# The end of a fused recommendation kernel: the last tile's banks dealt out anew, its last folds on VectorE, and a first top layer computed block by block

## The chip, the core and the metric

The kernel runs on one core of one Trainium2 chip. The time is the device time of that core in microseconds (us). The engines are TensorE (PE, with its weight loads PEld), VectorE (DVE), ScalarE (ACT), GpSimd (POOL) and SyncE (SP), which issues most of the DMAs. Each engine runs its own instruction stream in order; semaphores join them.

## What is computed

For 1024 samples, 39 embedding tables are gathered into e (1024 x 39 x 16). Three layers of a compressed interaction network (CIN) follow, then a small network on top:

```python
def _cin_layer(X0, Xi, W, b):
    H = W.shape[0]
    F0_, Fi = (X0.shape[1], Xi.shape[1])
    Wr = W.reshape(H, F0_, Fi)
    return jnp.einsum('hjk,bjd,bkd->bhd', Wr, X0, Xi) + b[None, :, None]
...
for W, b in Ws:
    Xi = _cin_layer(X0, Xi, W, b)
    res.append(Xi.sum(axis=2))
z = jnp.concatenate(res, axis=1)
...
h = jnp.concatenate([z, dense_ctx], axis=1)
h = jnp.maximum(h @ W_top1 + b_top1, 0.0)
h = jnp.maximum(h @ W_top2 + b_top2, 0.0)
y = h @ W_top3
```

All of it is float32. The third CIN layer is needed only summed over d, so the kernel never forms it: it makes a "gram" for each sample, the sum over d of X2 times X0, and multiplies that by W2.

## The kernel before

A **tile** is 128 rows, 8 samples by 16 values of d; there are 128 tiles (`TILES`). Four tiles are a chunk (the unit of layer 0 and its DMAs), 16 tiles (128 samples) a batch tile (`TPB`), and there are 8 batch tiles.

*Layer 1, ten steps a tile.* `layer1_bank(n, s)` on TensorE multiplies the tile by the weights of 4 fields (3 in one step) with three matmuls, L410 to L412, into one of five PSUM banks `y`, the bank (10 n + s) mod 5. The bank is then scaled by the field's embedding value, sample by sample, and summed over fields. The steps in `ACT_STEPS` are scaled by ScalarE into `prods` (L580) and added up by GpSimd: three sums L321 and a fold L325 into `psum2`. The steps in `DVE_STEPS` are accumulated by VectorE into `acc` (L713, first ones L708 and L710). GpSimd's `finish_tile` then adds the two (L328, `total`) and folds once more (L333) into `x2t`, the tile's second-layer result.

*Gram.* `gram_tile(n)` (L421) needs `x2t` of the tile and runs two tiles later, at step 6, into PSUM bank `gr`. ScalarE copies it into `gram` (`read_gram`, L590) at step 7. The grams of the last two tiles come after the last bank.

*Top, once per batch tile.* All of it uses PSUM bank `tl`, one user after the other, through `tl_ready` and `tl_done`: the transpose of the 16 dense inputs (L428, copied to `dnT` by L596), the third CIN layer `layer2` as 13 pieces of 3 matmuls (L435), its copy with bias to `z2T` (L599), `top1` (L445 to L448: for each of four blocks of 128 outputs the parts of z0, of gram's row of z1, of z2 and of the dense inputs), four relus into `h1T` (L603), `top2` (L456, two halves), two relus (L608), `top3` (L463) and the copy to `y_sb` (L613), which SyncE stores. `tail_steps(k, after, s)` places these pieces among the steps of the next batch tile. For the last batch tile there is none: they run one after the other at the end.

The orders are written out by hand in three loops, one on each engine. Those that matter here:

```python
ACT_STEPS = (1, 4, 6, 9)
DENSE_AT = (1, 2)
...
            gram_tile(TILES - 2)
            gram_tile(TILES - 1)
            for after in range(TPB):
                for s in range(NB):
                    tail_steps(BT - 1, after, s)
```

Of the kernel before, what the change touches and what calls it, by code (L numbers as in the profile page):

```python
# [7 lines left out]
ALU = mybir.AluOpType  # L8
# [27 lines left out]
ACT_STEPS = (1, 4, 6, 9)  # L36
DVE_STEPS = tuple(s for s in range(NB) if s not in ACT_STEPS)
NA, ND1 = len(ACT_STEPS), len(DVE_STEPS)
Y_BANKS = 5
# [29 lines left out]

MACS_TO = [sum(fields(BANK_ORDER[s]) for s in DVE_STEPS[:n + 1]) for n in range(ND1)]  # L70
MACS = MACS_TO[-1]


def cin_tower(nc, dense_ctx, ids, tables, W_top1, b_top1, W_top2, b_top2, W_top3,
# [3 lines left out]
    with ctx:  # L78
# [51 lines left out]
        dn = sb("dn", [P, ND])  # L130
        dnT = sb("dnT", [ND, P])
        h1T = sb("h1T", [P, TOP1 // P, P])
        h2T = sb("h2T", [P, TOP2 // P, P])
# [40 lines left out]
        tl_done = sem("tl_done")  # L174
        y_free = sem("y_free")

        block = ctx.enter_context(nc.Block())
# [9 lines left out]
        def gram_use(n):  # L187

            return n + min(CHUNKS, (n + 2) // TPC + 2)

        def tl_use(k, n):
# [6 lines left out]
        def _(sp):  # L198
# [34 lines left out]
            def store_y(k):  # L233
                sp.wait_ge(tl_done, tl_use(k, TL_USES))
                sp.dma_start(out[k * P:(k + 1) * P, :].rearrange("b o -> o b"), y_sb[:, :]).then_inc(y_free, 16)
# [54 lines left out]
        def _(pool):  # L290
# [59 lines left out]
        def _(pe):  # L350
# [34 lines left out]
            def layer0(q, t):  # L385
                if t == 0:
# [4 lines left out]
                          start=(t == 0), stop=(t == T0 - 1)).then_inc(l0_mm, 1)  # L391

            def layer1_bank(n, s):
# [8 lines left out]
                if m >= 0 and was in DVE_STEPS:  # L402
                    pe.wait_ge(macs, m * MACS + MACS_TO[DVE_STEPS.index(was)])
                elif m >= 0:
                    pe.wait_ge(prods_ready, m * NA + ACT_STEPS.index(was) + 1)
                bank = y[(n * NB + s) % Y_BANKS]
                ready = yd_ready if s in DVE_STEPS else ya_ready
# [52 lines left out]
            def top3(k):  # L460
# [32 lines left out]
            for n in range(TILES):  # L493
                q, d = divmod(n, TPC)
                i, u = divmod(n, TPB)
                for s in range(NB):
# [8 lines left out]
                    if i >= 1:  # L505
                        tail_steps(i - 1, u, s)
                    layer1_bank(n, s)
            gram_tile(TILES - 2)
            gram_tile(TILES - 1)
            for after in range(TPB):  # L510
                for s in range(NB):
                    tail_steps(BT - 1, after, s)

        @block.scalar
        def _(act):
# [53 lines left out]
            def layer1_bank(n, s):  # L569
                q, d = divmod(n, TPC)  # L570
                e = ACT_STEPS.index(s)
                k = BANK_ORDER[s]
# [46 lines left out]
            for n in range(TILES):  # L619
                q, d = divmod(n, TPC)  # L620
                i, u = divmod(n, TPB)
                for s in range(NB):
# [9 lines left out]
                    if i >= 1:  # L632
                        tail_steps(i - 1, u, s)
                    if s in ACT_STEPS:
                        layer1_bank(n, s)
            read_gram(TILES - 2)
            read_gram(TILES - 1)
            for after in range(TPB):
                for s in range(NB + 2):
                    tail_steps(BT - 1, after, s)  # L640

        @block.vector
        def _(dve):
# [47 lines left out]
            def layer1_bank(n, s):  # L691
                q, d = divmod(n, TPC)
                e = DVE_STEPS.index(s)
                k = BANK_ORDER[s]
# [7 lines left out]
                for j in range(fields(k)):  # L702
                    m = MACS_TO[e] - fields(k) + j
                    a = acc[:, n % 2, m % 2, :]
# [15 lines left out]
            for n in range(TILES):  # L720
                q, d = divmod(n, TPC)
                for s in range(NB):
# [4 lines left out]
                    if at == S_XL and q + 1 < CHUNKS:  # L727
                        split_x1(q + 1)
                    if s in DVE_STEPS:
                        layer1_bank(n, s)  # L730


# [20 lines left out]
```

## Time and profile before

| | us |
|---|---|
| median of 3 runs | 1375.97 (1375.07 to 1376.07) |
| the profiled execution | 1375.65 |
| its span in the profile | 1373.9 |
| TensorE busy in the span | 1313.0 |
| VectorE, ScalarE, GpSimd busy | 1022.7, 754.1, 1078.7 |
| last bank's matmuls done, about | 1344.7 |
| last relu of the top, start of its third layer | 1371.5 |

The times in the profile count from the start of the span. The span covers the instructions of the profiled execution; 1.75 us of its own time lie around it.

### The profile page before, as it was taken

The page shows a single profiled execution, that of the slowest core. Times are in us where ns is not written, and L with a number is a line of the kernel's source. Part 1 is how long each engine was busy: PE and PEld are TensorE (multiplying, and loading weights), DVE is VectorE, ACT ScalarE, POOL GpSimd, SP SyncE. Part 2 cuts the span into 40 slices and gives each one's busy share as a digit, 9 for nine tenths or more (in the row PEclk, how much of TensorE's full clock was granted, in tenths as well). Part 3 has the DMA queues.
Part 4 walks back from the last instruction along what each step waited for, and adds up shares of the span by engine and source line. Part 5 has one row for each costly group of instructions (what it writes and reads, how often), then busy time and mean ns, then how long its engine had stood idle before and what let it go on. Part 6 is the DMA issues. An engine that isn't in the chain of part 4 may idle for free.

```text
span 1373.9 us, 21764 instructions
## 1 busy us (share of the span) xinstructions
PE 1313.0 (96%) x5941; PEld 1013.0 (74%) x5941; DVE 1022.7 (74%) x3266; ACT 754.1 (55%) x2593; POOL 1078.7 (79%) x1090
## 2 busy tenths in 40 slices
PE   2499999999999999999999999999999999999997
PEld 2367677877778777787778777787777877787786
DVE  2178798768887688768877688776887868876881
ACT  2155565456655466546655556555665556655672
POOL 7678888887888878888788878888788886654672
PEclk9699999999999999999999999999999999999999
DMA  9431311113111131213202131111312122021000
GB/s 267 87 110 49 62 59 49 49 38 79 52 53 46 30 79 45 67 52 49 61 25 73 45 78 49 58 41 29 79 53 66 45 25 84 30 71 43 1 1 1
DMA packets 119818, 78.26 MB, mean 57 GB/s; under 512 B 83192, under 2 KB 88832, under 8 KB 119440
## 3 DMA queue, kind: packets, MB, share of 16 engines
q1 hardware_dynamic: 109712, 74.30, 19.4%
q0 software_dynamic: 9984, 2.58, 2.0%
q8 instruction: 47, 0.77, 0.2%
q14 instruction: 75, 0.61, 0.1%
HBM read 72.97 MB, written 3.87 MB: 56 GB/s over the span
## 4 chain that ended last, share of the span: by engine, by line
PE 86%; POOL 7%; DVE 3%; issue 2%; ACT 1%; DMA 1%; SPq 0%; POOLq 0%; DVEq 0%; ACTq 0%
PE y L410 19%; PE y L412 19%; PE y L411 19%; PE l L390 13%; PE tl L435 5%; PE gr L421 5%; POOL e_land L304 5%; DVE acc L713 2%; PE gr L381 1%; POOL psum L321 1%; PE tl L456 1%; PE tl L448 1%; PE tl L445 1%; POOL total L328 1%; POOL psum L325 1%
## 5 line engine op out<-in xcount | busy, mean ns | idle before, releaser
L580 ACT ACTIVATE prods<-y,e_sc 128x128 f32<-128x128 f32 x2048 | 583.5, 372 | 532.1 <-PE y L412 400.0
L713 DVE SCALAR_TENSOR_TENSOR acc<-y,e_sc,acc 128x128 f32<-128x128 f32 x2688 | 738.3, 341 | 183.8 <-PE y L412 181.7
L410 PE MATMUL y<-w1hi,x1hi 128*128 128x512 f32 (+1 forms) x1280 | 594.5, 464 | 6.2 <-DVE acc L713 4.1
L412 PE MATMUL y<-w1hi,x1lo 128*128 128x512 f32 (+1 forms) x1280 | 494.6, 386 | 0.0
L411 PE MATMUL y<-w1lo,x1hi 128*128 128x512 f32 (+1 forms) x1280 | 494.5, 386 | 0.0
L321 POOL TENSOR_TENSOR psum<-psum,prods 128x512 f32<-128x512 f32 x256 | 349.2, 1364 | 126.7 <-ACT prods L580 102.7
L304 POOL DMA_INDIRECT e_land<-in_tbl,ids_sb x312 | 304.9, 977 | 88.6 <-issue 63.8
L410 PEld LDWEIGHTS y<-w1hi,x1hi 128*128 128x128 f32 x1280 | 240.9, 188 | 94.5 <-issue 22.0
L411 PEld LDWEIGHTS y<-w1lo,x1hi 128*128 128x128 f32 x1280 | 241.3, 189 | 76.2 <-issue 35.9
L412 PEld LDWEIGHTS y<-w1hi,x1lo 128*128 128x128 f32 x1280 | 240.2, 188 | 49.0
L390 PE MATMUL l<-pairs,w0t 117*128 117x512 f32 x448 | 230.6, 598 | 0.2 <-DVE pairs L677 0.2
L677 DVE TENSOR_TENSOR pairs<-x0a,x0s 117x512 f32<-117x512 f32 x224 | 201.2, 898 | 21.6 <-DMA x0s<-x_scratch 20.1
L321 POOL TENSOR_TENSOR psum<-prods 128x512 f32<-128x512 f32 x128 | 166.8, 1303 | 29.8 <-ACT prods L580 29.6
L328 POOL TENSOR_TENSOR total<-psum,acc 128x256 f32<-128x256 f32 x128 | 102.8, 803 | 10.0
L708 DVE SCALAR_TENSOR_TENSOR acc<-y,e_sc,b1rep 128x128 f32<-128x128 f32 x128 | 44.2, 345 | 80.2 <-POOL total L328 54.6
L325 POOL TENSOR_TENSOR psum<-psum 128x256 f32<-128x256 f32 x128 | 97.5, 762 | 4.7
L390 PEld LDWEIGHTS l<-pairs,w0t 117*128 117x128 f32 x448 | 85.3, 191 | 20.2 <-issue 3.8
L421 PE MATMUL gr<-diag,x2t 128*128 128x320 f32 x256 | 91.0, 437 | 5.8 <-POOL x2t L333 4.2
L435 PEld LDWEIGHTS tl<-gram,w2T 128*128 128x128 f32 x624 | 84.5, 194 | 13.3 <-issue 5.1
L559 ACT ACTIVATE diag<-e_sc,mask 128x156 f32<-128x156 f32 x256 | 88.3, 435 | 0.0
L435 PE MATMUL tl<-gram,w2T 128*128 128x128 f32 x624 | 86.2, 278 | 0.5 <-ACT dnT L596 0.5
L421 PEld LDWEIGHTS gr<-diag,x2t 128*128 128x128 f32 x256 | 47.7, 189 | 43.6 <-issue 33.1
(57 smaller groups left out, 520.6 us busy)
## 6 DMA issues: line engine op xcount, KB each, us to landing
x0s<-x_scratch SPq DMA_DIRECT2D x224, 234.0 KB
x0a<-x_scratch SPq DMA_DIRECT2D x32, 234.0 KB
e_land<-in_tbl,ids_sb POOLq DMA_INDIRECT x312, 2.4
gram<-in_L_rec_W SPq DMA_DIRECT2D x2, 2496.0 KB, 12.0
x_scratch<-e_land SPq DMA_DIRECT2D x32, 104.0 KB, 3.9
w2T<-in_L_rec_W SPq DMA_DIRECT2D x2, 760.5 KB, 7.9
wt<-in_W_top SPq DMA_DIRECT2D x1, 768.0 KB
w2T<-in_L_rec_W SPq DMA_DIRECT2D x2, 370.5 KB, 7.8
```

Source lines behind the costliest of these rows:

```text
L304: pool.indirect_dma_start(out=e_land[:, f, :], out_offset=None, in_=tables[f], in_offset=bass.IndirectOffsetOnAxis(ap=ids_sb[:, f:f + 1], ...
L321: pool.tensor_tensor(psum4[:, :], left, prods[:, e + 1, :], ALU.add).then_inc(prods_added, 1)
L328: pool.tensor_tensor(total[:, :], psum2[:, :], acc[:, n % 2, :, :].rearrange("p m h -> p (m h)"), ALU.add).then_inc(folded, 1)
L390: pe.matmul(l0[:, :], lhsT=w0t[:, t, :], rhs=pairs[:, m % P_SLOTS, :], start=(t == 0), stop=(t == T0 - 1)).then_inc(l0_mm, 1)
L410: pe.matmul(bank[:, 0:w], lhsT=hi, rhs=w1hi[:, cols], start=True, stop=False)
L411: pe.matmul(bank[:, 0:w], lhsT=hi, rhs=w1lo[:, cols], start=False, stop=False)
L412: pe.matmul(bank[:, 0:w], lhsT=lo, rhs=w1hi[:, cols], start=False, stop=True).then_inc(ready, 1)
L421: pe.matmul(gr[:, 0:TB * JX], lhsT=x2t[:, n % X2_SLOTS, :], rhs=diag[:, q % 2, d, :, :].rearrange("p b j -> p (b j)"), start=True, stop=Tr ...
L435: ins = pe.matmul(tl[:, 0:P], lhsT=w2T[:, j, :], rhs=gram[k % 2][:, j, :], start=(j == 0), stop=(j == F - 1))
L580: ins = act.activation(prods[:, e, j * H:(j + 1) * H], bank[:, j * H:(j + 1) * H], ACT.Copy, scale=e_sc[:, q % 2, d, k * JB + j:k * JB + j ...
L677: dve.tensor_tensor(pairs[:, m % P_SLOTS, :], x0a[:, q % 2, :], x0s[0:PR, t, :], ALU.mult)\
L713: ins = dve.scalar_tensor_tensor(a, yj, x, a, ALU.mult, ALU.add)
```

## The change

It touches only the end of the program.

- In the last tile ScalarE takes steps 0, 2, 4 and 6 and VectorE the others.
- GpSimd stops after the fold L325 of the last tile; the two adds that make `x2t` are done by VectorE.
- The dense inputs of the last batch tile are transposed and copied at step 5 of tile 124.
- The gram of tile 126 runs ahead of the last bank.
- The first top layer of the last batch tile has a PSUM bank for each block: the parts of z0 and of the dense inputs run ahead of the last gram, the parts of z1 ahead of the third CIN layer, the parts of z2 behind it.
- Each block's relu starts when the block is done, two on ScalarE and two on VectorE. The second top layer has a bank for each half, one relu on each engine.
- Ten semaphores and one SBUF tensor are new. The helpers `act_steps(n)`, `dve_steps(n)` and `macs_to(n)` give the former constants tile by tile, and `bank_read(n, s)` holds TensorE's old wait for a bank's reader.

```diff
 ACT_STEPS = (1, 4, 6, 9)
-DVE_STEPS = tuple(s for s in range(NB) if s not in ACT_STEPS)
-NA, ND1 = len(ACT_STEPS), len(DVE_STEPS)
+LAST_ACT_STEPS = (0, 2, 4, 6)
...
+LAST = BT - 1
+LAST_DENSE_AT = (12, 5)
...
+        def last_bank(m):
+            return y[(TILES * NB - Y_BANKS + m) % Y_BANKS]
...
                 wait(pool, prods_added, (n + 1) * (NA - 1))
                 pool.tensor_tensor(psum2[:, :], psum4[:, 0:2 * H], psum4[:, 2 * H:4 * H], ALU.add).then_inc(folded, 1)
+                if n == TILES - 1:
+                    return
                 wait(pool, folded, 2 * n + 1)
...
+            def last_top1_start():
+                pe.wait_ge(x1_split, 2 * CHUNKS)
+                pe.wait_ge(tl_done, tl_use(LAST, 1))
+                for m in range(TOP1 // P):
+                    cols = slice(m * P, (m + 1) * P)
+                    bank_read(TILES - 1, NB - Y_BANKS + m)
+                    pe.matmul(last_bank(m)[:, 0:P], lhsT=wt1[:, 0, cols], rhs=z0T[:, LAST % 2, :], start=True, stop=False)
+                    pe.matmul(last_bank(m)[:, 0:P], lhsT=wt1d[:, cols], rhs=dnT[:, :], start=False, stop=False)
+            def last_tail():
+                pe.wait_ge(gr_read, gram_use(TILES - 1) + 1)
+                for m in range(TOP1 // P):
+                    pe.matmul(last_bank(m)[:, 0:P], lhsT=wt1[:, 1, m * P:(m + 1) * P], rhs=gram[LAST % 2][:, F, :],
+                              start=False, stop=False)
+                for n in range(F // 3):
+                    layer2(LAST, n)
+                pe.wait_ge(last_z2, 1)
+                for m in range(TOP1 // P):
+                    pe.matmul(last_bank(m)[:, 0:P], lhsT=wt1[:, 2, m * P:(m + 1) * P], rhs=z2T[:, :],
+                              start=False, stop=True).then_inc(last_top1, 1)
+                bank_read(TILES - 1, NB - 1)
+                pe.wait_ge(last_h1_act, 2)
+                pe.wait_ge(last_h1_dve, 2)
+                for m, bank in enumerate((last_bank(Y_BANKS - 1), tl)):
+                    for t in range(TOP1 // P):
+                        ins = pe.matmul(bank[:, 0:P], lhsT=wt2[:, t, m * P:(m + 1) * P], rhs=h1T[:, t, :],
+                                        start=(t == 0), stop=(t == TOP1 // P - 1))
+                    ins.then_inc(last_top2, 1)
+                pe.wait_ge(last_h2_act, 1)
+                pe.wait_ge(last_h2_dve, 1)
+                for t in range(TOP2 // P):
+                    ins = pe.matmul(gr[0:1, 0:P], lhsT=wt3[:, t:t + 1], rhs=h2T[:, t, :],
+                                    start=(t == 0), stop=(t == TOP2 // P - 1))
+                ins.then_inc(last_top3, 1)
...
                         tail_steps(i - 1, u, s)
+                    if i == LAST and (u, s) == LAST_DENSE_AT:
+                        dense_transpose(LAST)
+                    if n == TILES - 1 and s == NB - 1:
+                        gram_tile(n - 1)
                     layer1_bank(n, s)
-            gram_tile(TILES - 2)
+            last_top1_start()
             gram_tile(TILES - 1)
-            for after in range(TPB):
-                for s in range(NB):
-                    tail_steps(BT - 1, after, s)
...
                         tail_steps(i - 1, u, s)
-                    if s in ACT_STEPS:
+                    if i == LAST and (u, s - 1) == LAST_DENSE_AT:
+                        act.wait_ge(tl_ready, tl_use(LAST, 1))
+                        act.activation(dnT[:, :], tl[0:ND, 0:P], ACT.Copy).then_inc(tl_done, 1)
+                    if s in act_steps(n):
                         layer1_bank(n, s)
             read_gram(TILES - 2)
             read_gram(TILES - 1)
-            for after in range(TPB):
-                for s in range(NB + 2):
-                    tail_steps(BT - 1, after, s)
+            act.wait_ge(tl_ready, tl_use(LAST, 2))
+            act.activation(z2T[:, :], tl[:, 0:P], ACT.Identity, bias=b2sum[:, :]).then_inc(last_z2, 1)
+            for m in range(2):
+                act.wait_ge(last_top1, m + 1)
+                act.activation(h1T[:, m, :], last_bank(m)[:, 0:P], ACT.Relu, bias=bt1x[:, m:m + 1]).then_inc(last_h1_act, 1)
+            act.wait_ge(last_top2, 1)
+            act.activation(h2T[:, 0, :], last_bank(Y_BANKS - 1)[:, 0:P], ACT.Relu, bias=bt2[:, 0:1]).then_inc(last_h2_act, 1)
+            act.wait_ge(last_top3, 1)
+            act.wait_ge(y_free, (LAST + 1) * 16)
+            act.activation(y_sb[:, :], gr[0:1, 0:P], ACT.Copy).then_inc(last_y, 1)
...
+            dve.wait_ge(folded, 2 * TILES - 1)
+            dve.wait_ge(macs, TILES * MACS)
+            dve.tensor_tensor(last_total[:, :], psum2[:, :], acc[:, (TILES - 1) % 2, :, :].rearrange("p m h -> p (m h)"),
+                              ALU.add).then_inc(last_summed, 1)
+            dve.wait_ge(last_summed, 1)
+            dve.wait_ge(gr_ready, gram_use(TILES - 1 - X2_SLOTS) + 1)
+            dve.tensor_tensor(x2t[:, (TILES - 1) % X2_SLOTS, :], last_total[:, 0:H], last_total[:, H:2 * H], ALU.add)\
+                .then_inc(x2_ready, 1)
+            for m in range(2, TOP1 // P):
+                dve.wait_ge(last_top1, m + 1)
+                dve.tensor_scalar(h1T[:, m, :], last_bank(m)[:, 0:P], bt1x[:, m:m + 1], 0.0, ALU.add, ALU.max)\
+                    .then_inc(last_h1_dve, 1)
+            dve.wait_ge(last_top2, 2)
+            dve.tensor_scalar(h2T[:, 1, :], tl[:, 0:P], bt2[:, 1:2], 0.0, ALU.add, ALU.max).then_inc(last_h2_dve, 1)
```

TensorE, from the last bank to the start of the third CIN layer. The rows are as the program orders them: matmuls, out<-operands and output shape, with the semaphores waited for; `y4` is the last bank, `gr` the gram's. Before:

```order
L410 MATMUL y4<-w1hi,x1hi 128x512 [waits prods_ready]
L411 MATMUL y4<-w1lo,x1hi 128x512
L412 MATMUL y4<-w1hi,x1lo 128x512
L421 MATMUL gr<-diag,x2t 128x320 [waits gr_read,diag_made,x2_ready] x2
L428 MATMUL tl<-ident,dn 16x128 [waits tl_done,dense_loaded]
L435 MATMUL tl<-gram1,w2T 128x128 [waits gr_read,tl_done]
```

After the change:

```order
L460 MATMUL gr<-diag,x2t 128x320 [waits gr_read,diag_made,x2_ready]
L449 MATMUL y4<-w1hi,x1hi 128x512 [waits prods_ready]
L450 MATMUL y4<-w1lo,x1hi 128x512
L451 MATMUL y4<-w1hi,x1lo 128x512
L513 MATMUL y0<-z0T,wt1 128x128 [waits macs,tl_done,x1_split]
L514 MATMUL y0<-dnT,wt1d 128x128
L513 MATMUL y1<-z0T,wt1 128x128 [waits prods_ready]
L514 MATMUL y1<-dnT,wt1d 128x128
L513 MATMUL y2<-z0T,wt1 128x128 [waits macs]
L514 MATMUL y2<-dnT,wt1d 128x128
L513 MATMUL y3<-z0T,wt1 128x128 [waits macs]
L514 MATMUL y3<-dnT,wt1d 128x128
```

The transpose of the dense inputs (L428) is gone from here, one gram stands ahead of the last bank, and four pairs of parts stand ahead of the last gram, four more parts behind it.

TensorE, from the third CIN layer to the end. Before (the block of L445 to L448 comes four times, one shown):

```order
L435 MATMUL tl<-gram1,w2T 128x128 x38
L445 MATMUL tl<-z0T,wt1 128x128 [waits tl_done,x1_split]
L446 MATMUL tl<-gram1,wt1 128x128
L447 MATMUL tl<-z2T,wt1 128x128
L448 MATMUL tl<-dnT,wt1d 128x128
L456 MATMUL tl<-h1T,wt2 128x128 [waits tl_done]
L456 MATMUL tl<-h1T,wt2 128x128 x7
L463 MATMUL tl<-h2T,wt3 1x128 [waits tl_done]
L463 MATMUL tl<-h2T,wt3 1x128
```

After:

```order
L474 MATMUL tl<-gram1,w2T 128x128 x38
L525 MATMUL y0<-z2T,wt1 128x128 [waits last_z2]
L525 MATMUL y1<-z2T,wt1 128x128
L525 MATMUL y2<-z2T,wt1 128x128
L525 MATMUL y3<-z2T,wt1 128x128
L532 MATMUL y4<-h1T,wt2 128x128 [waits last_h1_dve,last_h1_act,macs]
L532 MATMUL y4<-h1T,wt2 128x128 x3
L532 MATMUL tl<-h1T,wt2 128x128 x4
L538 MATMUL gr<-h2T,wt3 1x128 [waits last_h2_dve,last_h2_act]
L538 MATMUL gr<-h2T,wt3 1x128
```

Sixteen matmuls stood between the third CIN layer and the second top layer; four are left, and the waits are for two engines.

ScalarE, from step 6 of the last tile to the end. Before:

```order
L580 ACTIVATE prods<-y1,e_sc 128x128 [waits prods_added,ya_ready]
L580 ACTIVATE prods<-y1,e_sc 128x128 x3
L590 ACTIVATE gram1<-gr 128x40x8 [waits gr_ready]
L580 ACTIVATE prods<-y4,e_sc 128x128 [waits prods_added,ya_ready]
L580 ACTIVATE prods<-y4,e_sc 128x128 x3
L590 ACTIVATE gram1<-gr 128x40x8 [waits gr_ready] x2
L596 ACTIVATE dnT<-tl 16x128 [waits tl_ready]
L599 ACTIVATE z2T<-tl,b2sum 128x128 [waits tl_ready]
L603 ACTIVATE h1T<-tl,bt1x 128x128 [waits tl_ready]
L603 ACTIVATE h1T<-tl,bt1x 128x128 x3
L608 ACTIVATE h2T<-tl,bt2 128x128 [waits tl_ready]
```

After:

```order
L657 ACTIVATE prods<-y1,e_sc 128x128 [waits prods_added,ya_ready]
L657 ACTIVATE prods<-y1,e_sc 128x128 x3
L667 ACTIVATE gram1<-gr 128x40x8 [waits gr_ready] x3
L719 ACTIVATE z2T<-tl,b2sum 128x128 [waits tl_ready]
L722 ACTIVATE h1T<-y0,bt1x 128x128 [waits last_top1]
L722 ACTIVATE h1T<-y1,bt1x 128x128 [waits last_top1]
L724 ACTIVATE h2T<-y4,bt2 128x128 [waits last_top2]
L727 ACTIVATE y_sb<-gr 1x128 [waits y_free,last_top3]
```

The products of a last bank (`y4`) are gone from behind the gram's copy, three gram copies follow each other, and half of the relus have left.

## Rows read from the trace of the kernel before

**Rows 1.** The page: the span, and TensorE's busy time.

```profile
span 1373.9 us, 21764 instructions
...
PE 1313.0 (96%) x5941; PEld 1013.0 (74%) x5941; DVE 1022.7 (74%) x3266; ACT 754.1 (55%) x2593; POOL 1078.7 (79%) x1090
```

**Rows 2.** Chain of waits: start, us, what; x2 is two passes.

```profile
1341.39 0.54 PE gr L421 x2
...
1344.72 1.15 ACT prods L580 x4
...
1345.93 1.26 POOL psum L321
...
1347.27 0.72 POOL psum L325
...
1349.38 1.45 PE gr L421 x2
...
1350.85 0.44 ACT gram L590
...
1351.49 10.32 PE tl L435 x78
...
1364.94 0.42 PE tl L445 x2
1365.36 0.22 PE tl L446 x2
...
1365.81 0.41 PE tl L448 x2
...
1367.54 1.15 ACT h1T L603 x4
...
1368.73 2.07 PE tl L456 x16
...
1371.50 0.61 PE tl L463 x4
```

**Rows 3.** Stretches of the end: start and end, us, busy by engine, PEclk, DMA, GB/s.

```profile
1346.00:1347.50 1.50, 0.00 (x0) 0.00 (x0) 0.00 (x0) 0.18 (x1) 1.42 (x2) 1.00 0.00 0
1347.50:1349.38 1.88, 0.00 (x1) 0.00 (x1) 0.00 (x0) 0.00 (x0) 1.67 (x3) 0.50 0.00 0
1349.38:1354.30 4.92, 4.46 (x16) 3.45 (x17) 0.00 (x0) 0.58 (x2) 0.00 (x0) 0.50 0.00 0
1354.30:1361.80 7.50, 7.49 (x67) 7.30 (x66) 0.00 (x0) 0.00 (x0) 0.00 (x0) 1.00 0.01 2
```

**Rows 4.** Timeline, TensorE: the last gram, and the idle time ahead of it.

```profile
1349.38 1.44 PE L421 MATMUL gr<-diag,x2t 128*128 128x320 f32 x2 [4.16 <-POOL x2t L333]
```

**Rows 5.** Timeline, TensorE, around an earlier transpose: start, us.

```profile
233.15 0.40 PE L412 MATMUL y<-w1hi,x1lo 128*128 128x512 f32 x1
...
233.73 0.39 PE L411 MATMUL y<-w1lo,x1hi 128*128 128x512 f32 x1
```

**Rows 6.** Timelines of TensorE, ScalarE, VectorE and GpSimd in the last tile.

```profile
1341.23 0.70 PE L421 MATMUL gr<-diag,x2t 128*128 128x320 f32 x2
...
1342.66 1.14 ACT L580 ACTIVATE prods<-y,e_sc 128x128 f32<-128x128 f32 x4 [0.79 <-PE y L412]
1343.68 0.46 ACT L590 ACTIVATE gram<-gr 128x320 f32<-128x320 f32 x1
...
1343.36 2.16 DVE L713 SCALAR_TENSOR_TENSOR acc<-y,e_sc,acc 128x128 f32<-128x128 f32 x8 [0.80 <-PE y L412]
...
1342.11 1.29 POOL L321 TENSOR_TENSOR psum<-prods 128x512 f32<-128x512 f32 x1
```

**Rows 7.** Single lines of VectorE: ns min/median/max, first and last start.

```profile
L656 DVE TENSOR_TENSOR x0s<-w2T x19: 223/226/228, 15.7 to 18.2; 128x39 f32<-128x39 f32 x19
...
L677 DVE TENSOR_TENSOR pairs<-x0a,x0s x224: 671/697/1745, 61.9 to 1303.4; 117x512 f32<-117x512 f32 x112
...
L710 DVE TENSOR_SCALAR acc<-y,e_sc x128: 331/340/347, 74.3 to 1338.5; 128x128 f32<-128x128 f32 x128
```

More of the change, by code:

```diff
@@ L36 @@
 ACT_STEPS = (1, 4, 6, 9)
-DVE_STEPS = tuple(s for s in range(NB) if s not in ACT_STEPS)
-NA, ND1 = len(ACT_STEPS), len(DVE_STEPS)
+LAST_ACT_STEPS = (0, 2, 4, 6)
+NA, ND1 = len(ACT_STEPS), NB - len(ACT_STEPS)
 Y_BANKS = 5
@@ L67, in fields, with act_steps, dve_steps, macs_to @@
     return min(JB, F - JB * k)
-MACS_TO = [sum(fields(BANK_ORDER[s]) for s in DVE_STEPS[:n + 1]) for n in range(ND1)]
-MACS = MACS_TO[-1]
+def act_steps(n):
+    return ACT_STEPS if n < TILES - 1 else LAST_ACT_STEPS
+def dve_steps(n):
+    return [s for s in range(NB) if s not in act_steps(n)]
+def macs_to(n):
+    return [sum(fields(BANK_ORDER[s]) for s in dve_steps(n)[:e + 1]) for e in range(ND1)]
+MACS = macs_to(0)[-1]
+LAST = BT - 1
+LAST_DENSE_AT = (12, 5)
 def cin_tower(nc, dense_ctx, ids, tables, W_top1, b_top1, W_top2, b_top2, W_top3,
@@ L131, in cin_tower @@
         dnT = sb("dnT", [ND, P])
+        last_total = sb("last_total", [P, 2 * H])
         h1T = sb("h1T", [P, TOP1 // P, P])
@@ L175, in cin_tower @@
         y_free = sem("y_free")
+        last_summed = sem("last_summed")
+        last_z2 = sem("last_z2")
+        last_top1 = sem("last_top1")
+        last_h1_act = sem("last_h1_act")
+        last_h1_dve = sem("last_h1_dve")
+        last_top2 = sem("last_top2")
+        last_h2_act = sem("last_h2_act")
+        last_h2_dve = sem("last_h2_dve")
+        last_top3 = sem("last_top3")
+        last_y = sem("last_y")
         block = ctx.enter_context(nc.Block())
@@ L233, in store_y @@
             def store_y(k):
-                sp.wait_ge(tl_done, tl_use(k, TL_USES))
+                if k == LAST:
+                    sp.wait_ge(last_y, 1)
+                else:
+                    sp.wait_ge(tl_done, tl_use(k, TL_USES))
                 sp.dma_start(out[k * P:(k + 1) * P, :].rearrange("b o -> o b"), y_sb[:, :]).then_inc(y_free, 16)
@@ L391, in layer0, with bank_read @@
                           start=(t == 0), stop=(t == T0 - 1)).then_inc(l0_mm, 1)
+            def bank_read(n, s):
+                if s in act_steps(n):
+                    pe.wait_ge(prods_ready, n * NA + act_steps(n).index(s) + 1)
+                else:
+                    pe.wait_ge(macs, n * MACS + macs_to(n)[dve_steps(n).index(s)])
             def layer1_bank(n, s):
@@ L401, in layer1_bank @@
                 m, was = divmod(n * NB + s - Y_BANKS, NB)
[L402 to L405, printed above, removed]
+                if m >= 0:
+                    bank_read(m, was)
                 bank = y[(n * NB + s) % Y_BANKS]
-                ready = yd_ready if s in DVE_STEPS else ya_ready
+                ready = ya_ready if s in act_steps(n) else yd_ready
                 hi = x1hi[:, q % 2, d * P:(d + 1) * P]
@@ L570, in layer1_bank @@
                 q, d = divmod(n, TPC)
-                e = ACT_STEPS.index(s)
+                e = act_steps(n).index(s)
                 k = BANK_ORDER[s]
@@ L633, in _ @@
                         tail_steps(i - 1, u, s)
-                    if s in ACT_STEPS:
+                    if i == LAST and (u, s - 1) == LAST_DENSE_AT:
+                        act.wait_ge(tl_ready, tl_use(LAST, 1))
+                        act.activation(dnT[:, :], tl[0:ND, 0:P], ACT.Copy).then_inc(tl_done, 1)
+                    if s in act_steps(n):
                         layer1_bank(n, s)
@@ L692, in layer1_bank @@
                 q, d = divmod(n, TPC)
-                e = DVE_STEPS.index(s)
+                e = dve_steps(n).index(s)
                 k = BANK_ORDER[s]
@@ L702, in layer1_bank @@
                 for j in range(fields(k)):
-                    m = MACS_TO[e] - fields(k) + j
+                    m = macs_to(n)[e] - fields(k) + j
                     a = acc[:, n % 2, m % 2, :]
@@ L728, in _ @@
                         split_x1(q + 1)
-                    if s in DVE_STEPS:
+                    if s in dve_steps(n):
                         layer1_bank(n, s)
+            dve.wait_ge(folded, 2 * TILES - 1)
[12 more added lines that the diff above has]
+            dve.tensor_scalar(h2T[:, 1, :], tl[:, 0:P], bt2[:, 1:2], 0.0, ALU.add, ALU.max).then_inc(last_h2_dve, 1)
 def kernel(**inputs):
```

1 line of the change is left out of this document (added).

## The prediction

> **What bounds the kernel now.** I read the page first. The span is 1373.9 us and TensorE is busy for 1313.0 us of it, 96% [rows 1]. So for almost the whole run only TensorE's own work counts, and the change leaves that work alone up to the last tiles. Every term below therefore lies in the last 30 us, and I read the other views there only.
>
> The chain of waits, from the last bank's products on, shows what follows what [rows 2]: ScalarE's products of the last bank (1344.72), the last GpSimd sum (1345.93), its three folds (from 1347.27), the last gram matmul (1349.38), its copy (1350.85), the 39 matmuls of the third CIN layer (1351.49 to 1361.81), z2T (from 1361.8), the first top layer (to 1367.5), its four relus (1367.54), the second top layer (1368.73), and the third (1371.50). No two of these overlap. The cut into stretches adds what the chain hides [rows 3]: TensorE does nothing until 1349.38; it had been idle for 4.16 us [rows 4]. Its granted clock is 1.00 (2.4 GHz) until 1347.5, 0.50 (1.2 GHz) from there to about 1354.3, and 1.00 again for the rest. So the gram matmul and about 2.8 us of the third layer ran at half the clock.
>
> **The order of work around the last tile.** ScalarE multiplies steps 1, 4, 6, 9 of a tile; in the last tile it will take 0, 2, 4, 6. The last three banks (7, 8, 9) then all go to VectorE. I follow the three engines from the rows of that tile.
>
> *TensorE, dense part.* The transpose of the dense inputs moves from the end into tile 124. There TensorE is the bound, so it shifts everything. In an earlier batch tile the same transpose stretched the distance from L412 to L411, around it, to 0.58 us (233.15 to 233.73) [rows 5], where two steps of 0.23 are normal: 0.12 us. The ends are 0 and its whole 0.27. ScalarE's copy of it lies in ScalarE's slack (it waited 0.79 us before the products at 1342.66 [rows 6]). Its load was long since made, since SyncE issues it ahead of chunk 28. All later times get +0.12.
>
> *TensorE, gram of tile 126 ahead of the last bank.* It needs ScalarE to have read the gram of 125, and that read stands behind the products of step 6 in ScalarE's order, now as before: it ended at 1343.68+0.46 = 1344.14 [rows 6], now 1344.26. The last bank's slot would begin at 1343.96, so TensorE waits 0.3 us, then the gram takes 0.54 (its slice of the chain in the stream [rows 2]) and 0.1 for a weight load that nothing hides. Products of the last bank could start at 1344.72; on VectorE they can now from 1344.72+0.12+0.3+0.54+0.1 = 1345.8, and TensorE's own stream is free at about 1345.6. Behind the wait stand the last bank's three matmuls; VectorE is who wants them.
>
> *VectorE.* Eight multiply-adds took 2.16 us from 1343.36 [rows 6], so 0.26 apart. Banks 7 and 8 end at 1345.64, hence bank 9, ready at 1345.8, costs it only 0.16 of waiting. Four more end at 1345.8+3x0.26+0.34 = 1346.9.
>
> *GpSimd.* It was free for tile 127 at 1342.11 [rows 6]. The products of steps 0 and 2 are ready by then, those of 4 at about 1342.2, and those of 6 at 1343.9. Three sums back to back at 1.35 apart (1.26 to 1.30 each) run from 1342.25 to 1346.3, and the one fold left to it takes 0.72 [rows 2]: 1347.1. This, not VectorE, ends last. Before, it ended at 1347.99.
>
> *The two folds on VectorE.* No row has a 128x256 or 128x128 add of two SBUF tensors on VectorE. The rows around it are 223 ns for 39 columns and 671 ns (least) for 512 [rows 7]; by the line between them 0.43 and 0.31. The ends are 0.22 and 0.70 each. Taken: x2 ready at 1347.15+0.43+0.05+0.31 = 1347.9; with the ends 1347.6 to 1348.6.
>
> *TensorE, parts without z2 ahead.* Behind the last bank it now runs four pairs: a z0 part (128 rows of weights) and a dense part (16 rows). Of the old blocks a z0 part behind a dense part cost 0.42 and a dense part 0.41, against 0.22 for a part behind one of its own height [rows 2]. Four pairs: 0.22+0.41 for the first, 3x0.83 for the others, 3.1 us. From 1345.6 that is 1348.7 to 1348.8, later than x2 at any of its ends. So the last gram waits for TensorE, not for VectorE, and the folds' price costs nothing; it would if they took over 1.6 us together.
>
> A rule of the Trainium skill speaks against this placing: TensorEngine Tiling (Array Packing), Key Properties, says that a change of the array's tiling mode drains the engine. By it all seven changes of height are paid, and the trace agrees (0.42 against 0.22); if they were free, 8x0.22 = 1.8 us, the gram would start with x2 at 1347.9 and the whole would end 0.9 us sooner.
>
> *Gram, copy, third layer.* TensorE has no gap now, so the clock should stay at 1.00. The gram cost 1.45 at 0.50 [rows 2]; at full clock two passes last 0.70 [rows 6], with the load 0.8. It ends at 1349.6, ScalarE's copy 0.44 later, TensorE goes on at 1350.1. There are new in the way: four gram parts (0.33+3x0.22 = 1.0), which stood in the first top layer. The third layer starts at 1351.1, 0.4 before the old 1351.49. It took 10.32 with about 2.8 us at half clock; at full clock 1.4 less, 8.9. Check: 67 records in 7.5 us of full clock [rows 3] are 0.112 a pass, 78 passes 8.7, and 0.2 for the last to leave. z2 is ready at 1360.0 instead of 1361.8: 1.8 gained.
>
> *First top layer.* From ScalarE's start on z2T to the end of the relus it took 1361.8 to 1368.73, 6.9. Now: 0.5 for z2T and the hand-over (kept), 0.46 until block 0 has left the array, the others 0.22 apart, block 3 at +1.12. ScalarE relus 0 and 1, VectorE 2 and 3 (340 ns for a bank slice with one scalar column [rows 7]); the last begins at +1.2 and ends at +1.55, with the signal +1.6. That is 0.5+1.6 = 2.1, so 4.8 gained, and the second top layer starts at 1362.1.
>
> *Second top layer.* 2.07 of matmuls and 0.7 of relus on the chain (1368.73 to 1371.50 [rows 2]). ScalarE does half 0 under half 1's matmuls; only one VectorE relu is left: 2.07+0.34+0.06 = 2.47, 0.3 gained. The third layer and the store are as before.
>
> **Sum.** 1.8+4.8+0.3 = 6.9 us, of which about 1.4 is the clock in the third layer. The profiled execution took 1375.65 us (1.75 us outside its span); it becomes 1368.7. It stands 0.3 under the median of the three runs, so the forecast is 1375.97 - 6.9 = **1369.0 us**, -0.5%. A measurement of this kernel can tell about 0.2% (2.75 us) from no change.
>
> **Rivals.**
> 1. *The clock falls all the same.* For: it fell only 2.3 us after TensorE had stopped, and the new stretch from 1345.6 holds thin matmuls of 16 rows, hand-overs and a wait of 0.5. Against: it stayed at 1.00 from 1361.8 on through the same thin parts and two pauses of about 1.2 us. If a stretch as long as before (6.8 us) runs at 0.50, half of it less its waits comes back, about 3 us: 1372.0. The Trainium skill, TensorE: Matmul & The Clock Gate, Part 1, says that half rate is the default and activity releases it, which would be this case's rule; the trace so far has activity enough everywhere but in the gap of 4.2 us.
> 2. *The pairs are cheaper or not the bound.* The gram then starts with x2 at 1347.9: 0.9 better, 1368.1. Against: all the changes of height in the old blocks were paid.
> 3. *The end isn't shortened as it says.* The new waits (h1 from two engines, bank by bank) would cost as much as the relus they share. For 4.2 of the 6.9 us to vanish each of the nine new hand-overs would have to take 0.5 instead of the 0.04 of the chain. Time: 1373.2 or more, no measurable change.
> 4. *Slower: the clock falls at the pairs and stays low to the end.* Then each pass costs 0.223 instead of 0.112: 16 passes of the pairs +1.8, gram +0.7, gram parts +0.9, third layer +8.7, z2 parts +0.9, second layer +1.8, third +0.4, together +15: 1384. It decides from 6.9 us, some 62 passes at half clock. Against: in the trace the clock came back under the third layer's own matmuls, 4.9 us after they and the gram began.
>
> **How the numbers follow.** Forecast 0.72 (own range 1368.2 to 1370.0: the transpose, the waits and relus each within 0.3), rival 1 0.12, rival 2 0.10, rival 3 0.04, rival 4 0.02. Forecast, rivals 1 and 2 are all faster: 0.94. Same 0.04, slower 0.02. The range 1367.6 to 1371.5 takes in the forecast, rival 2 with spread, and the milder half of rival 1, in which less than the whole 6.8 us is slow.
>
> **What would show it.** In the changed profile: the granted clock 1.00 from 1345 to the end; GpSimd's last fold near 1347.1; two VectorE adds done before 1348.6; TensorE busy without a gap until the last gram, which starts near 1348.8 and is released by its own queue; the third layer starting near 1351.1 and lasting 8.9; top relus on two engines at once; second top layer starting 6.6 us earlier than before. I am wrong if the third layer lasts over 10 us (clock), if the last gram waits for VectorE, or if the distance from z2T to the second top layer is over 3 us.

## The result, and the profile after

The median of six runs is 1369.99 us (1368.56 to 1372.16), against 1375.52 us (1374.44 to 1376.82) in six runs of the kernel before: a ratio of 0.996, 95% interval 0.995 to 0.9971. That is 5.5 us less, where 6.9 was forecast, and 1.0 us above the forecast of 1369.0; it lies in the stated range of 1367.6 to 1371.5. Two more series of five runs gave 1369.69 and 1369.83, ratio 0.9955 each (0.9941 to 0.9968), 6.3 and 6.5 us under the kernel before in the same series (1375.96 and 1376.29). The profiled execution took 1370.72 us.

The page of the changed kernel:

```profile
span 1369.0 us, 21766 instructions
...
PE 1312.0 (96%) x5941; PEld 1012.6 (74%) x5941; DVE 1026.3 (75%) x3271; ACT 754.8 (55%) x2590; POOL 1078.2 (79%) x1088
```

TensorE lost 1.0 us of busy time, the span 4.9; so most of the gain is waiting time that is gone. The chain of waits of the changed kernel, with columns as in [rows 2]:

```profile
1345.90 0.22 PE y L513 x2
1346.12 0.41 PE y L514 x2
1346.54 0.42 PE y L513 x2
...
1349.03 0.75 PE gr L460 x2
...
1349.81 0.45 ACT gram L667
...
1350.30 1.86 PE y L519 x8
1352.15 9.65 PE tl L474 x78
...
1361.83 0.38 ACT z2T L719
...
1362.25 0.95 PE y L525 x6
...
1363.22 0.62 DVE h1T L828 x2
...
1363.98 1.13 PE y L532 x8
1365.11 0.91 PE tl L532 x8
...
1366.04 0.36 DVE h2T L831
1366.40 0.14 issue
1366.54 0.61 PE gr L538 x4
```

The last gram begins at 1349.03 against 1349.38, but ends at 1349.78 against 1350.83. The third CIN layer (L474) runs from 1352.15 to 1361.80: it ends where it ended before. In absolute times the whole gain of this execution lies behind it: the second top layer starts at 1363.98 against 1368.73, the third at 1366.54 against 1371.50. And the third layer took 9.65 us instead of the 8.9 forecast, the four gram parts ahead of it 1.86 instead of 1.0. The stretches say why (columns as in [rows 3]):

```profile
1346.00:1350.00 4.00, 3.77 (x18) 2.36 (x16) 1.78 (x6) 0.20 (x1) 1.13 (x2) 1.00 0.00 0
1350.00:1352.00 2.00, 1.70 (x9) 1.71 (x10) 0.00 (x0) 0.24 (x1) 0.00 (x0) 0.64 0.04 8
1352.00:1354.00 2.00, 2.00 (x11) 2.00 (x11) 0.00 (x0) 0.00 (x0) 0.00 (x0) 0.50 0.00 0
1354.00:1356.00 2.00, 2.00 (x20) 2.00 (x19) 0.00 (x0) 0.00 (x0) 0.00 (x0) 1.00 0.00 0
```

The granted clock fell to 0.50 at about 1350.6 and came back at 1354.0, 3.4 us later. In the kernel before it was at 0.50 for 6.8 us [rows 3]. I call such a stretch at 0.50 near the end a **fall**.

The body of the program and its end can be told apart, since the third matmul of step 8 of the last tile stands in every version ahead of all that moved on TensorE, but for the transpose of the dense inputs. From its start to the start of the copy of y the kernel before took 28.52 us (1343.61 to 1372.13) and the changed one 23.41 (1343.76 to 1367.17). I call this **the end** below. The body scatters by more than a microsecond between profiles (that matmul starts anywhere from 1342.8 to 1344.7 in those of this study), the end only by its clock.

### The profile page after: what moved, and what is told of

It reads as the page before. It is cut to its first block, busy times and chain, and to the rows that moved or that the text cites. A ratio compares the mean times of both kernels' runs of the same rounds, so it can differ in the third digit from the quotient of the medians.

```text
span 1369.0 us, 21766 instructions
## 1 busy us (share of the span) xinstructions
PE 1312.0 (96%) x5941; PEld 1012.6 (74%) x5941; DVE 1026.3 (75%) x3271; ACT 754.8 (55%) x2590; POOL 1078.2 (79%) x1088
## 4 chain that ended last, share of the span: by engine, by line
PE 86%; POOL 7%; DVE 3%; issue 2%; ACT 1%; DMA 1%; SPq 0%; POOLq 0%; DVEq 0%; ACTq 0%
PE y L449 19%; PE y L451 19%; PE y L450 19%; PE l L425 13%; PE tl L474 5%; PE gr L460 5%; POOL e_land L337 5%; DVE acc L800 2%; PE gr L416 1%; POOL psum L354 1%; PE tl L495 1%; PE tl L487 1%; PE tl L484 1%; POOL total L363 1%; POOL psum L358 1%
## 5 line engine op out<-in xcount | busy, mean ns | idle before, releaser
L451 PE MATMUL y<-w1hi,x1lo 128*128 128x512 f32 (+1 forms) x1280 | 494.8, 387 | 0.0
L450 PE MATMUL y<-w1lo,x1hi 128*128 128x512 f32 (+1 forms) x1280 | 494.6, 386 | 0.0
L450 PEld LDWEIGHTS y<-w1lo,x1hi 128*128 128x128 f32 x1280 | 241.4, 189 | 76.2 <-issue 35.8
L451 PEld LDWEIGHTS y<-w1hi,x1lo 128*128 128x128 f32 x1280 | 240.2, 188 | 48.8
L474 PEld LDWEIGHTS tl<-gram,w2T 128*128 128x128 f32 x624 | 84.2, 193 | 12.2 <-issue 5.1
L474 PE MATMUL tl<-gram,w2T 128*128 128x128 f32 x624 | 85.8, 277 | 0.0
```

The source lines that it names most:

```text
L474: ins = pe.matmul(tl[:, 0:P], lhsT=w2T[:, j, :], rhs=gram[k % 2][:, j, :], start=(j == 0), stop=(j == F - 1))
```

## The experiments

**The changed kernel again, twice** (no edit).

> The changed kernel once more, in five rounds, to see its levels. Its six runs so far lie at 1368.6 to 1369.3 and at 1370.7 to 1372.2, and its profiled run (1370.7) had the clock at half rate for about 3.4 us from 1350.7 on. Theory (the clock falls in some executions and not in others): runs without the fall at about 1369.0, as predicted, runs with it 1.7 us later, so two groups, and a mean granted clock over the span of 0.990 in the quick ones against 0.989 and less in the late ones. Rival (ordinary scatter): the times vary as much and the clock doesn't go with them.

Measured: 1369.69 us, five runs. This profile had no fall. Its chain, then its stretches:

```profile
1350.89 1.16 PE y L519 x8
1352.05 8.72 PE tl L474 x78
...
1360.80 0.38 ACT z2T L719
```

```profile
1350.00:1352.00 2.00, 1.47 (x11) 1.11 (x10) 0.00 (x0) 0.44 (x1) 0.00 (x0) 1.00 0.00 0
1352.00:1354.00 2.00, 2.00 (x20) 2.00 (x19) 0.00 (x0) 0.00 (x0) 0.00 (x0) 1.00 0.04 8
```

The gram parts take 1.16 and the third layer 8.72 us, at a clock of 1.00 throughout, and the end is 21.78 us, 1.63 shorter than 23.41. So one program has two ends.

> The changed kernel in the same call, as the measure for the other three. 1369.7, in two groups about 1.7 us apart if the fall of the clock comes in some executions only; its profile shows one or the other: third CIN layer 8.72 us (no fall) or over 9.4 us (fall).

Measured: 1369.83 us; its profile had a fall from about 1350.7 to 1354.1, third layer 9.73, end 23.40. So two of three profiles of this program have the fall, and their ends agree to 0.01. The other runs have only their time and a mean granted clock over the span. Over all 16 the seven with a clock of 0.990 average 1369.15 us, the nine with less 1370.60: the time goes with the clock, as the first theory has it and plain scatter does not. That the nine are nine falls is an estimate. Every profile also has a clock of 0.50 for some 27 us or more within its first 70 us. In the profile of the last version below it is 3.4 us more than in the others, and the mean is 0.989 though the end has no fall.

The kernel before varies in the same way: of its 44 runs beside the later series the 26 with a clock of 0.988 or 0.989 average 1375.3, the 18 with 0.984 to 0.986 average 1377.3. Its profile (0.988) is of the first kind; there is none of the second.

**Two changes of height instead of eight** (the prediction counted seven, without the one at the gram).

```diff
                     pe.matmul(last_bank(m)[:, 0:P], lhsT=wt1[:, 0, cols], rhs=z0T[:, LAST % 2, :], start=True, stop=False)
-                    pe.matmul(last_bank(m)[:, 0:P], lhsT=wt1d[:, cols], rhs=dnT[:, :], start=False, stop=False)
+                for m in range(TOP1 // P):
+                    pe.matmul(last_bank(m)[:, 0:P], lhsT=wt1d[:, m * P:(m + 1) * P], rhs=dnT[:, :], start=False, stop=False)
```

> The early parts in another order: the four z0 parts first, then the four dense parts (16 rows of weights), so that the height of the weights changes twice instead of eight times. Theory: six changes at 0.2 us are saved, 1.2 us; x2 of the last tile was ready at 1347.99, so the last gram starts at about 1348.0 instead of 1348.96 and the end comes 0.9 us sooner than in the changed kernel, about 1369.1 against 1370.0. If the thin stretch is what lets the clock fall, it is now shorter (2.1 instead of 3.1 us), and the fall should be rarer: up to 1.7 us more. Rival (height doesn't matter, the parts cost 0.4 because they are single): same time as the changed kernel.

Measured: 1367.54 us (1367.05 to 1368.04), ratio 0.994 (0.9926 to 0.9954); end 20.87, no fall. TensorE's timeline:

```profile
1344.76 1.05 PE L513 MATMUL y<-z0T,wt 128*128 128x128 f32 x8
1345.74 1.15 PE L515 MATMUL y<-dnT,wt1d 16*128 16x128 f32 x8
1347.06 0.81 PE L460 MATMUL gr<-diag,x2t 128*128 128x320 f32 x2 [0.17 <-DVE x2t L825]
```

The eight small parts take 2.3 us up to the gram instead of 3.2, and the gram now waits 0.17 us for x2. The end is 0.91 us shorter at the same clock, and the six changes of height saved cost about 0.2 us each, as the rows said, until x2 is the bound. The new order also takes consecutive parts to different banks; that isn't what saves, since in the kernel before two parts of one height into the same bank follow each other in 0.22 us [rows 2]. That its times are 2.1 us better than the changed kernel's and lie close together agrees with rarer falls, but five runs don't show it.

**Work in the gap behind the gram.**

```diff
             gram_tile(TILES - 1)
+            for _ in range(2):
+                pe.matmul(tl[:, :], lhsT=x1hi[:, 1, 384:512], rhs=w1hi[:, 0:512], start=True, stop=True)
             last_tail()
```

> Adds two matmuls of 128x512 in the layer 1 format, whose result nobody reads, between the last gram and its copy's wait, where TensorE idled for 0.53 us. Theory A (that idle time lets the clock fall): the clock stays at full rate in the third CIN layer, 1.7 us sooner in the runs that had the fall. Theory B (the 3.2 us of small parts ahead of it are the cause): the clock falls as before, time the same or 0.1 us later.

Measured: 1369.22 us (1368.57 to 1370.43), end 21.78 without a fall. Its profile and four of its five runs had a clock of 0.990, one had 0.988. The changed kernel has 0.990 in seven of 16 runs, so this is inconclusive: the filler costs nothing, and whether it made the fall rarer would need more runs.

**The early parts behind the gram.**

```diff
+            gram_tile(TILES - 1)
             last_top1_start()
-            gram_tile(TILES - 1)
             last_tail()
```

> The z0 and dense parts stand behind the last gram instead of ahead of it, so TensorE waits for x2 with nothing to do and the parts fall partly under ScalarE's copy of the gram. Forecast by the rows of the changed profile: gram starts at 1348.0 (x2), 1.0 sooner; its copy ends at 1349.3; the pairs run from 1348.6 to 1351.9, so the gram parts start at 1351.9 instead of 1350.3: 1.6 us later than the changed kernel. TensorE then idles for about 2.0 us before the gram instead of working on the parts. Theory B (small parts do it): the clock falls as in the changed kernel. If idle time does it: it falls earlier, near 1348, and costs as much or more. Total 1371.5 to 1373.

Measured: 1374.89 us (11 runs), 1.9 above the top of what was expected, ratio 0.9991 (0.9982 to 1.0); end 27.92: nearly all that the change had gained is gone. Stretches and chain:

```profile
1345.00:1347.00 2.00, 0.01 (x1) 0.00 (x0) 1.76 (x6) 0.00 (x0) 1.22 (x2) 1.00 0.00 0
...
1349.00:1354.00 5.00, 5.00 (x15) 3.43 (x15) 0.00 (x0) 0.04 (x1) 0.00 (x0) 0.50 0.00 0
...
1356.00:1358.00 2.00, 2.00 (x15) 2.00 (x14) 0.00 (x0) 0.00 (x0) 0.00 (x0) 0.68 0.00 0
```

```profile
1349.72 0.72 PE y L513 x2
```

TensorE idled for 2.13 us ahead of the gram at 1347.14. The clock fell at about 1347.0, before the last gram or any small part had run, so here nothing but the idle time stands ahead of the fall. It came back at about 1357.3, some 10 us later; a part of 16 rows at 0.50 cost 0.72 instead of 0.41, and all eight fell into it. I had put the loss at what the changed kernel pays; the clock did not return under these parts, and did 3.2 us after the gram parts (full height) had begun.

**All parts late, and the same with the gap filled.** The first kernel takes the early parts and the gram parts away and does all four parts block by block behind z2T:

```diff
                 pe.wait_ge(last_z2, 1)
                 for m in range(TOP1 // P):
+                    cols = slice(m * P, (m + 1) * P)
+                    pe.matmul(last_bank(m)[:, 0:P], lhsT=wt1[:, 0, cols], rhs=z0T[:, LAST % 2, :], start=True, stop=False)
+                    pe.matmul(last_bank(m)[:, 0:P], lhsT=wt1[:, 1, cols], rhs=gram[LAST % 2][:, F, :], start=False, stop=False)
+                    pe.matmul(last_bank(m)[:, 0:P], lhsT=wt1d[:, cols], rhs=dnT[:, :], start=False, stop=False)
```

The second adds to it:

```diff
             last_top1_start()
+            for _ in range(9):
+                pe.matmul(tl[:, :], lhsT=x1hi[:, 1, 384:512], rhs=w1hi[:, 0:512], start=True, stop=True)
             gram_tile(TILES - 1)
```

(The first has the gram ahead of the waits in `last_top1_start`, which are over by then.)

> The changed kernel with all parts of the first top layer behind z2, block after block in four banks; no part ahead. By the rows: the last gram starts with x2, 1.0 us sooner, and the third CIN layer another 0.9 us sooner for the missing gram parts; the blocks cost 1.28 each instead of 0.22 (+4.2). Without the clock 2.3 us later than the changed kernel. But TensorE then idles for 2.1 us ahead of the last gram. If the clock falls as it did with the pairs behind the gram (there from 1347.0), the gram and part of the third layer run at half rate: up to 2.5 us more. So 2.3 us (clock up) to 4.8 us (clock down) later; the parts ahead are then the largest part of the gain.

> The kernel with all parts of the first top layer late, and nine matmuls of 128x512 in the layer 1 format, whose result nobody reads, in the 2.1 us in which TensorE waited for x2. They take 9x0.23 = 2.05 us, so the gram starts as before or 0.1 later, and the program does the same useful work on the same path. Theory (it is the thin or idle stretch ahead of the last gram that lets the clock fall): the clock stays at full rate through the third CIN layer, which takes 8.7 us instead of 11.7, and the kernel comes 2.5 to 3 us sooner than without the nine: about 1371. Rival (the clock falls by something else at the end, the waits behind the gram say): third layer as long as without them, time the same.

Measured: 1373.96 us (10 runs, ratio 0.9985, 0.9976 to 0.9995) without, 1371.59 (6 runs of another series, ratio 0.9968, 0.9956 to 0.998) with the nine; ends 27.22 and 24.24. The idle time, the third layer in the chain, and a stretch of it, without:

```profile
1348.32 0.87 PE L460 MATMUL gr<-diag,x2t 128*128 128x320 f32 x2 [2.12 <-DVE x2t L822]
```

```profile
1350.02 11.70 PE tl L474 x78
```

```profile
1350.00:1355.00 5.00, 4.98 (x23) 5.00 (x24) 0.00 (x0) 0.00 (x0) 0.00 (x0) 0.50 0.00 0
```

and with them:

```profile
1345.52 2.33 PE L587 MATMUL tl<-w1hi,x1hi 128*128 128x512 f32 x9
```

```profile
1349.20 8.96 PE tl L474 x78
```

```profile
1350.00:1355.00 5.00, 5.00 (x47) 5.00 (x47) 0.00 (x0) 0.00 (x0) 0.00 (x0) 1.00 0.01 3
```

With nine useless matmuls in a gap of 2.12 us the gram starts 2.56 us after the last bank's third matmul instead of 2.52, and yet the end is 3.0 us shorter. The clock is at 0.50 for 6.8 us without them (about 1349.0 to 1355.8), and at 1.00 throughout with them. The runs agree with the two profiles: nine of the ten without the filler have a mean clock of 0.989 or less, one of the six with it. This shows that what TensorE does ahead of the last gram bears on the clock of what follows. It doesn't settle it in each execution: the tenth run without the filler has a clock of 0.990 and took 1370.80 us. Between the two ends without a fall, 24.24 and 21.78, lie the parts themselves: 2.5 us.

**Banks, folds and relus, one at a time.** The bank deal undone:

```diff
-LAST_ACT_STEPS = (0, 2, 4, 6)
+LAST_ACT_STEPS = (1, 4, 6, 9)
```

> The changed kernel with ScalarE's banks of the last tile as before (steps 1, 4, 6, 9); all else as changed. Theory (the bank deal shortens the way to x2): ScalarE's products of the last bank end 1.15 us after it is ready, GpSimd's third sum and fold follow (1.3 and 0.75) and the two VectorE adds (0.8), so the last gram starts about 4.2 us after the last bank's matmuls, against 3.2 us in the changed kernel, where TensorE's own early parts end it: 1.0 us later. TensorE has then a gap of 0.9 us. Rival (the early parts alone set the start): no change at all.

Measured: 1371.71 us (10 runs), ratio 0.9968 (0.9959 to 0.9978). Chain:

```profile
1345.06 1.15 ACT prods L657 x4
...
1346.27 1.26 POOL psum L354
...
1349.17 0.82 PE gr L460 x2
```

The last gram starts 4.55 us after the last bank's third matmul, against 3.45: 1.1 us. The end is 24.25, with a fall; 0.84 over the changed kernel's with one. The medians lie further apart, 1.7 to 2.0 us. TensorE here idles for 1.02 us ahead of the gram, and none of the ten runs has a mean clock of 0.990, where seven of the changed kernel's 16 have: this agrees with more frequent falls, but rests on the mean clock and one profile.

The folds on GpSimd (with VectorE's two adds and their waits taken out):

```diff
-                if n == TILES - 1:
-                    return
```

> The changed kernel with the last two folds on GpSimd again. They take 0.72 and 0.45 with 0.08 between, so x2 is ready at 1348.55 by the times of the changed profile, 0.56 later than with VectorE, but still ahead of the last gram's start at 1348.96. Theory: TensorE's early parts hide it, the time from the last bank to the end stays within 0.1 us. Rival: the folds are on the path, 0.6 us later.

Measured: 1369.34 us; TensorE's timeline:

```profile
1345.69 0.39 PE L449 MATMUL y<-w1hi,x1lo 128*128 128x512 f32 x1
...
1349.15 0.81 PE L458 MATMUL gr<-diag,x2t 128*128 128x320 f32 x2
```

3.46 us from the last bank's third matmul to the gram, against 3.45. The end is 23.40 with a fall, the same to 0.01. The folds are hidden here. In the grouped order the gram does wait for x2, and there VectorE's shorter folds would count; that no run shows.

All relus on ScalarE (VectorE's three taken out, TensorE waiting for four and two of ScalarE's):

```diff
-            for m in range(2):
+            for m in range(4):
                 act.wait_ge(last_top1, m + 1)
...
+            act.wait_ge(last_top2, 2)
+            act.activation(h2T[:, 1, :], tl[:, 0:P], ACT.Relu, bias=bt2[:, 1:2]).then_inc(last_h2_act, 1)
```

> The changed kernel with all relus on ScalarE, bank by bank as changed. Four relus 0.29 apart from 1362.78 end at 1363.98 where VectorE's last one ended at 1363.84: 0.1 to 0.2 us. In the second layer ScalarE does its second relu when VectorE did: no more than 0.05. So sharing the relus over two engines is worth 0.2 us and the starting bank by bank nearly all of the gain there. Rival (sharing is what counts): 0.6 us later or more.

Measured: 1368.89 us; ScalarE's relus, and three pieces of the chain:

```profile
1360.68 1.14 ACT L720 ACTIVATE h1T<-y,bt1x 128x128 f32<-128x128 f32 x4 [0.58 <-PE y L525]
```

```profile
1361.83 0.14 issue
...
1364.03 0.38 ACT h2T L724
1364.40 0.04 issue
```

The end is 21.78 without a fall, the same as with VectorE's help. In the first layer ScalarE alone releases TensorE 0.08 later (1.81 us after the z2 parts begin, against 1.73). In the second it gives that back: TensorE restarted 0.04 us after ScalarE's relu, and 0.14 after VectorE's (1366.40 in the chain of the changed kernel). The engine isn't the reason: ahead of the second layer of this same run, where TensorE waits for ScalarE and for one more semaphore, the 0.14 stands behind ScalarE's relu too (1361.83). The 0.04 stands where this run waits for one semaphore alone. Sharing is worth nothing here.

**Versions that go further.** The first puts the gram parts behind the third layer, on top of the grouped order. The second adds to it the second top layer by blocks, which is the edit shown:

```diff
-                pe.wait_ge(last_h1_act, 2)
-                pe.wait_ge(last_h1_dve, 2)
-                for m, bank in enumerate((last_bank(Y_BANKS - 1), tl)):
-                    for t in range(TOP1 // P):
+                for t in range(TOP1 // P):
+                    pe.wait_ge(last_h1_act if t < 2 else last_h1_dve, t % 2 + 1)
+                    for m, bank in enumerate((last_bank(Y_BANKS - 1), tl)):
```

> The grouped order (four z0 parts, four dense parts ahead), and the four gram parts moved from ahead of the third CIN layer to behind it, where TensorE waits 0.46 us for ScalarE's z2T. The third layer starts 1.16 us sooner; behind it the four parts cost 0.9, of which 0.46 lies under z2T. Theory: 0.45 to 0.7 us sooner than grouped, 1367.0. Rival (the start of ScalarE's z2T and TensorE's restart take no account of it, or the clock falls in the gap): no gain.

Measured: 1368.35 us (1367.2 to 1368.6), ratio 0.9941; end 20.19, 0.68 less than grouped. By its profile the theory holds; its runs don't separate from grouped's 1367.54 of another series (ratios 0.9941 and 0.994).

> As the kernel before, and the second top layer takes the four blocks of h1 as their relus end, both halves at each block, instead of waiting for all four relus. In the profiles TensorE idled 0.57 us ahead of the second layer and began 0.8 us after the first relu had ended. Theory: 0.8 us less, 1366.2. Rival (each of the four waits costs a weight load that nothing hides, 0.1 us): 0.4 us.

Measured: 1367.16 us (1365.84 to 1367.69), ratio 0.993 (0.9916 to 0.9943), 2.7 us below the changed kernel in the same series and the best of all; end 19.51, 0.68 less again.

```profile
1359.16 1.06 PE L522 MATMUL y<-gram,wt 128*128 128x128 f32 x8
1360.05 1.06 PE L526 MATMUL y<-z2T,wt 128*128 128x128 f32 x8
1360.99 0.46 PE L532 MATMUL y<-h1T,wt 128*128 128x128 f32 x2
```

TensorE goes from the gram parts over the z2 parts into the second top layer without a gap.

## Why the prediction came out as it did

The range and the direction held. One step failed, by the mean clock in about half of the executions: "TensorE has no gap now, so the clock should stay at 1.00." It fell in two of three profiles, behind 3.2 us of small parts, the gram and a wait of 0.53 us. The forecast of 6.9 us is for an execution without a fall. Rival 1 had the fall, at a chance of 0.12 and a price of about 3 us for 6.8 us at half clock. The price was good for that length (3.0 us in the run with all parts late), but here the fall lasted 3.4 us and cost 1.6, and by the mean clock it came in about nine of 16 runs. That the median lies in the range bears out the sum less than it seems, since the range took in the milder half of rival 1.

Two readings had made the rival look less likely than it was. The case against it spoke of two pauses of about 1.2 us under which the clock had stayed up; TensorE's timeline before has one such pause (1.23 us ahead of the second top layer) and two shorter ones, of 0.55 and 0.72. And the sign set for it, a third layer of over 10 us, would not have caught this fall, under which that layer took 9.65.

The other steps, by the rows:

VectorE, GpSimd and TensorE in the last tile of the changed kernel:

```profile
1345.94 1.13 DVE L800 SCALAR_TENSOR_TENSOR acc<-y,e_sc,acc 128x128 f32<-128x128 f32 x4 [0.27 <-PE y L451]
1347.24 0.42 DVE L820 TENSOR_TENSOR last_total<-psum,acc 128x256 f32<-128x256 f32 x1 [0.17 <-POOL psum L358]
1347.70 0.29 DVE L824 TENSOR_TENSOR x2t<-last_total 128x128 f32<-128x128 f32 x1
```

```profile
1343.70 2.70 POOL L354 TENSOR_TENSOR psum<-psum,prods 128x512 f32<-128x512 f32 x2
1346.48 0.73 POOL L358 TENSOR_TENSOR psum<-psum 128x256 f32<-128x256 f32 x1
```

```profile
1344.43 0.78 PE L460 MATMUL gr<-diag,x2t 128*128 128x320 f32 x2 [0.28 <-ACT gram L667]
...
1348.96 0.81 PE L460 MATMUL gr<-diag,x2t 128*128 128x320 f32 x2
1350.30 1.86 PE L519 MATMUL y<-gram,wt 128*128 128x128 f32 x8 [0.53 <-ACT gram L667]
```

- *The gram ahead of the last bank* waited 0.28 us (0.3 forecast). VectorE then waited 0.27 us for the last bank's matmuls (0.16 forecast).
- *GpSimd's last fold* ended at 1347.21 (1347.1). *The two folds on VectorE* took 0.42 and 0.29 (0.43 and 0.31), with x2 at 1347.99 (1347.9). The line between a 39-column and a 512-column row was good to 0.02. That they cost and gain nothing in this order was shown by the run with the folds on GpSimd.
- *The early parts* took 3.2 us (3.1), all changes of height paid. The Trainium skill, TensorEngine Tiling (Array Packing), Key Properties, says that changing the tiling mode drains the engine. The grouped run, 0.91 us better, agrees that a change of height costs time; that the cost is a drain no trace here shows.
- *Gram, copy and third layer:* 8.72 us at full clock (8.9); without a fall z2T began 11.2 us after the gram's start, as forecast, and 12.9 with it.
- *First top layer:* 2.15 us from ScalarE's start on z2T (2.1). *Second:* 2.56 to the third layer's start (2.47); the sum had 0.06 for the hand-overs, and the one behind VectorE's relu alone took 0.14. The gain there is the first half's relu under the second half's matmuls; that VectorE does the last relu gives nothing.
- *Sum:* the end shrank by 6.74 us without a fall (28.52 to 21.78). The earlier transpose gives back 0.12 in the body: L451 to L450 around it took 0.58 us (1318.62 to 1319.20) instead of 0.46. That makes 6.6, where 6.9 was forecast. With the fall the end shrank by 5.11. The differences of the medians, 5.5, 6.3 and 6.5, lie between 5.11 and 6.74; the kernel before is in them with both its groups of runs.

By its parts: the bank deal brings the last gram forward by about 1.1 us, the folds and the sharing of relus give nothing, and the parts ahead most: 5.4 between the ends of 27.22 and 21.78, of which 3.0 is the clock that the idle TensorE had lost and 2.5 their own work. Each was taken out by itself, so they need not add up to the whole. The gram of tile 126 ahead of the last bank, the earlier transpose and the relus block by block were not taken out alone. The Trainium skill, TensorE: Matmul & The Clock Gate, Part 1, calls the half rate the default that activity lifts; the filled gap agrees (third layer 8.96 us at a clock of 1.00, against 11.70 with the clock at 0.50 until about 1355.8).

*Left open:* why the same program falls in some executions and not in others, and whether the wait behind the gram plays a part. The profile without a fall has its whole end 0.6 us later in the span (step 8's third matmul at 1344.36) than the two with one (1343.76 and 1343.80), and the same matmuls and waits up to where the clock falls.

## What to carry over

Where a kernel ends in a chain, price each link at both levels of TensorE's clock, and look at what TensorE does just ahead of it: here 2 us of idling went with a loss of 3 us later, and useless dense matmuls in the gap won them back. Work that is moved into a gap should leave the array's height alone where it can: all parts of one height first. Before two engines share a step, check that the step isn't already hidden by the order in which its pieces are released.

## What was not expected of the hardware

- One program's granted clock differs between executions on a single core: with the same instructions the clock fell for 3.4 us or not at all, worth 1.63 us at the end. The kernel before has two groups of runs by its mean clock, 2.0 us apart.
- In the run with the early parts behind the gram the clock, down when they began, stayed at 0.50 for all 5.5 us of the eight small parts (16 and 128 rows in turn), though TensorE counted as busy; under the third layer it returned.
